# A graph layer on one core: layer 2 of the inner pairs with standing W2 and split operands, half of the window adds on GpSimd, and layer 1 of a pair part by part

### What is the reference?

```python
h = jnp.maximum(_layernorm(x, axis=-1), 0.0)                       # x: 6250 x 128
agg = segment_sum(edge_attr, receivers, num_segments=6250)         # edge_attr: 106250 x 128, receivers sorted
hid = relu(concatenate([agg, h], axis=1) @ W1 + b1)                # W1: 256 x 512
out = x + hid @ W2 + b2                                            # W2: 512 x 128
```

### What does the change do?

Layer 2 of the ten inner pairs is done the other way round: W2, split into `w2_hi` and `w2_lo`, is the standing operand, and the hidden values, split into `hid_hi` and `hid_lo`, are the moving one, 12 float32r matmuls of 512 columns for a pair (`layer2_split`). The result has features on the partitions; ScalarE copies it out with the bias added, and TensorE turns it back with four transposes one block later (`turn_out`), where VectorE adds it to x. For the split ScalarE writes each ReLU twice (`relu_split`), and VectorE subtracts (`rest_of_hidden`). In every second block the window adds go to GpSimd, which reads a copy of the turned sums that ScalarE makes (`add_sums` of GpSimd). Layer 1 of a pair is done part by part, both halves of part t together and behind all turns (`layer1_pair`). The ring of edge buffers and that of one-hot matrices have 6 places instead of 8; the load of W2 still stands between those of rounds 6 and 7, and the stores of pairs come one block later.

```diff
-RING = 8
-HOTS = 8
+RING = 6
+HOTS = 6
...
-        ended = blocks_of(g)[-1] + 3
+        ended = blocks_of(g)[-1] + (3 if g < ONES else 4)
...
+        bias_col = sb("bias_col", [P, HT + 1])
+        w2_hi = sb("w2_hi", [P, HT, F], F32R)
+        w2_lo = sb("w2_lo", [P, HT, F], F32R)
+        hid_lo = sb("hid_lo", [P, HT, 2 * BLOCK], F32R)
+        turned = sb("turned", [P, 3 * F])
+        outT = sb("outT", [P, 2 * BLOCK])
...
+        full = w1
+        hidden = xs[:, NB - 9:NB - 1, :].rearrange("p (t b) n -> p t (b n)", t=HT)
+        hidden_late = edges[:, 0:2, :].rearrange("p a n -> p (a n)")[:, 0:HT * 2 * BLOCK].rearrange("p (t n) -> p t n", t=HT)
...
+            def add_sums(k):
+
+                first, last = chunks_by(k - 1), chunks_by(k)
+                _, bases = nc.values_load_multi_w_load_instructions(
+                    base_tab[0:1, first:last], engines=[pool.engine], min_val=0, max_val=N - 1,
+                    skip_runtime_bounds_check_because="clamped when written")
+                pool.wait_ge(turned_copied, (k - EARLY) // 2)
+                pool.wait_ge(agg_added, first)
+                order = list(range(first, last, 2)) + list(range(first + 1, last, 2))
+                for n, c in enumerate(order):
+                    if c == first + 1:
+                        pool.wait_ge(agg_added, first + n)
+                    win = aggT[:, bass.ds(bases[c - first], W)]
+                    at = (c - first) * W
+                    nc.gpsimd.tensor_tensor(win, turned[:, at:at + W], win, ALU.add).then_inc(agg_added, 1)
...
-            for b in range(2, NB):
+            for b in range(2, EARLY + 4):
                 spread(b)
+            for k in range(EARLY + 2, NB):
+                if group1(k) is not None:
+                    if k + 2 < NB:
+                        spread(k + 2)
+                    add_sums(k)
+                    if k + 3 < NB:
+                        spread(k + 3)
...
+            def relu_split(n, s):
+
+                if n == ONES:
+                    act.wait_ge(w1_ready, 2)
+                for t in range(HT):
+                    act.wait_ge(hidden_summed, n * HT + t + 1)
+                    if t == 0:
+                        act.wait_ge(out_summed, n)
+                    if n > ONES or t >= 2:
+                        act.wait_ge(hidden_lo_ready, (n - ONES) * HT + t - 1)
+                    nc.scalar.activation(full[:, t % 2, :], hid_ps[t][:, :], ACT.Relu, bias=bias_col[:, t:t + 1])
+                    nc.scalar.activation(hid_hi[:, t, :], hid_ps[t][:, :], ACT.Relu,
+                                         bias=bias_col[:, t:t + 1]).then_inc(hidden_ready, 1)
+
+            def out_copy(n):
+                act.wait_ge(out_summed, n + 1)
+                nc.scalar.activation(outT[:, :], out_ps[:, :], ACT.Identity,
+                                     bias=bias_col[:, HT:HT + 1]).then_inc(outT_ready, 1)
...
+                    if k == EARLY + 1:
+                        act.wait_ge(w2_landed, 16)
+                        nc.scalar.activation(w2_hi[:, :, :], w2[:, :, :], ACT.Copy).then_inc(w2_hi_ready, 1)
+                    normalise(k + 2)
+                elif one is not None:
                     h_out(k)
                     copy_sums(k)
+                    round_agg(k - 1, chunks_by(k - 1), place(k - 1), group_of(k - 1))
+                    h_out(k + 1)
+                    n = len(ROUNDS[k]) * F
+                    act.wait_ge(sums_turned, k + 1)
+                    act.wait_ge(agg_added, chunks_by(k - 1))
+                    nc.scalar.activation(turned[:, 0:n], turn_ps[:, 0:n], ACT.Copy).then_inc(turned_copied, 1)
+                    relu_split(one, one)
+                else:
                     copy_sums(k)
+                    if k + 1 < NB:
+                        normalise(k + 1)
+                    round_agg(k - 1, chunks_by(k - 1), place(k - 1), group_of(k - 1))
+                    out_copy(two)
+                    if k + 2 < NB:
+                        normalise(k + 2)
...
+            def rest_of_hidden(n, t):
+                dve.wait_ge(hidden_ready, n * HT + t + 1)
+                nc.vector.tensor_tensor(hid_lo[:, t, :], full[:, t % 2, :], hid_hi[:, t, :].bitcast(F32),
+                                        ALU.subtract).then_inc(hidden_lo_ready, 1)
...
+                    if k <= ONES:
+                        add_b2(k - 1)
+                    if one is not None and one > ONES and k > EARLY + 1:
+                        finish(one - 1, one - 1)
+                else:
+                    if k + 2 < NB:
+                        stats(k + 2)
+                    builds = ROUNDS[k + 1] if k + 1 < NB else []
+                    for t in range(HT):
+                        rest_of_hidden(two, t)
+                        if t < len(builds):
+                            build(builds[t])
+                        if t == 2:
+                            rest_of_h(k)
+                    rest_of_agg(k - 1, k - 1, place(k - 1))
+                    if k == NB - 1:
+                        add_b2(NB - 2)
...
+                if k == EARLY + 1:
+                    finish(two, two)
+                    dve.wait_ge(w2_hi_ready, 1)
+                    nc.vector.tensor_tensor(w2_lo[:, :, :], w2[:, :, :], w2_hi[:, :, :].bitcast(F32),
+                                            ALU.subtract).then_inc(w2_ready, 1)
...
+            finish(NS - 2, NS - 2)
...
+            def layer1_pair(n):
+
+                here = slice(start_of(n), start_of(n) + 2 * BLOCK)
+                pe.wait_ge(hidden_ready, n * HT)
+                pe.wait_ge(hT_lo_ready, blocks_of(n)[-1] + 1)
+                for t in range(HT):
+                    to = slice(t * P, (t + 1) * P)
+                    for i, (wt, v) in enumerate(((w1_hi, hT_hi), (w1_hi, hT_lo), (w1_lo, hT_hi))):
+                        nc.tensor.matmul(hid_ps[t][:, :], wt[:, 1, to], v[:, here], start=(i == 0), stop=False)
+                    if t == 0:
+                        pe.wait_ge(agg_lo_ready, blocks_of(n)[-1] + 1)
+                    for i, (wt, v) in enumerate(((w1_hi, agg_hi), (w1_hi, agg_lo), (w1_lo, agg_hi))):
+                        ins = nc.tensor.matmul(hid_ps[t][:, :], wt[:, 0, to], v[:, :], start=False, stop=(i == 2))
+                    ins.then_inc(hidden_summed, 1)
...
+            def layer2_split(n):
+
+                pe.wait_ge(out_added, n)
+                for t in range(HT):
+                    pe.wait_ge(hidden_lo_ready, (n - ONES) * HT + t + 1)
+                    for i, (wt, v) in enumerate(((w2_hi, hid_hi), (w2_hi, hid_lo), (w2_lo, hid_hi))):
+                        ins = nc.tensor.matmul(out_ps[:, :], wt[:, t, :], v[:, t, :], start=(t == 0 and i == 0),
+                                               stop=(t == HT - 1 and i == 2))
+                ins.then_inc(out_summed, 1)
+
+            def turn_out(n):
+
+                pe.wait_ge(outT_ready, n - ONES + 1)
+                for j in range(2 * BLOCK // P):
+                    ins = nc.tensor.transpose(out_ps[:, j * F:(j + 1) * F], outT[:, j * P:(j + 1) * P], ident[:, :])
+                ins.then_inc(out_turned, 1)
...
+                elif one is not None:
+                    sum_rounds(k)
+                    if one != ONES:
+                        turn_out(one - 1)
+                    turn_sums(k)
+                    turn_x(k + 1)
+                    if one != ONES:
+                        layer1_pair(one)
+                    else:
+                        layer1_agg(one, one, blocks_of(one)[-1] + 1)
                 else:
                     sum_rounds(k)
                     if k == FLAG + 1:
                         pe.wait_ge(over_read, 1)
-                    if two is not None:
-                        layer2(two, two)
-                    if one is not None and one != ONES:
-                        layer1_h(one, one)
+                    if two == ONES:
+                        pe.wait_ge(w2_ready, 1)
+                    layer2_split(two)
                     turn_sums(k)
                     if k + 1 < NB:
                         turn_x(k + 1)
-                    if one is not None:
-                        layer1_agg(one, one, blocks_of(one)[-1] + 1)
                 if k == FLAG:
                     pe.wait_ge(overrun_ready, 4)
                     pe.wait_ge(out_added, group1(FLAG))
                     turn_column_a(5)
                     turn_columns_bc(5).then_inc(overrun_turned, 1)
             layer1_h(NS - 1, NS - 1)
+            turn_out(NS - 2)
             layer1_agg(NS - 1, NS - 1, NB)
             layer2(NS - 1, NS - 1)
```

More of the change, by code:

```diff
@@ L44, in graph_layer @@
     assert FULL % TILES == 0 and REST == KREST * GR and 0 < KREST <= P and 0 < CC <= P
-    assert NLAST <= P and NB % 2 == 1
+    assert RING == 6 and NLAST <= P and NB % 2 == 1
     LAST_CUT = NLAST // 16 * 16
@@ L157, in graph_layer @@
         b1_row = sb("b1_row", [HT, P])
-        b1_col = sb("b1_col", [P, HT])
```

(142 more changed lines are left out.)

### What did one profiled run look like?

How to read it: one execution, slowest core, us unless ns; L and a number is a source line. 1 busy time by engine, 2 the same in 40 slices (tenths; PEclk the granted TensorE clock), 3 DMA queues, 4 the chain that set the end, 5 groups by cost and what they waited for, 6 DMA issues and landing times.

```text
span 199.3 us, 6821 instructions
## 1 busy us (share of the span) xinstructions
PE 190.6 (96%) x2568; PEld 163.2 (82%) x2568; DVE 131.8 (66%) x582; ACT 86.5 (43%) x188; POOL 43.4 (22%) x119
## 2 busy tenths in 40 slices
PE   7897899998999999999999999999999999999994
PEld 5586789776797898898898898898897898898894
DVE  2865775666877677678568669588487388575221
ACT  3454526433624634623714714813813704823440
POOL 6592202202211202210220220221121121220000
PEclk9999999999999999999999999999999999999999
DMA  6999999999999999999999999999999995010011
GB/s 203 382 374 378 362 373 377 375 375 377 376 377 376 375 379 383 383 392 387 381 378 388 377 385 380 376 385 378 341 376 378 311 376 167 4 53 3 0 53 44
DMA packets 44628, 62.47 MB, mean 313 GB/s; under 512 B 1822, under 2 KB 44300, under 8 KB 44594
## 3 DMA queue, kind: packets, MB, share of 16 engines
q1 hardware_dynamic: 44264, 61.66, 87.2%
q10 hardware_dynamic: 330, 0.36, 0.5%
HBM read 58.81 MB, written 3.20 MB: 311 GB/s over the span
## 4 chain that ended last, share of the span: by engine, by line
PE 79%; DMA 15%; SPq 2%; DVE 1%; issue 1%; DVEq 0%
PE bank L867 21%; PE bank L938 20%; PE bank L907 17%; PE bank L917 15%; DMA edges<-in_edge_attr 15%; PE bank L882 3%; PE bank L891 2%; SPq L303 1%; SPq L297 1%; DVE aggT L623 1%; DVE w_lo L642 0%; PE bank L860 0%; SPq L306 0%; PE bank L837 0%; SPq L327 0%
## 5 line engine op out<-in xcount | busy, mean ns | idle before, releaser
L867 PE MATMUL bank<-edges,onehot 128*32 128x128 f32 x1656 | 52.2, 275 | 2.7 <-DMA edges<-in_edge_attr 1.6
L867 PEld LDWEIGHTS bank<-edges,onehot 128*32 128x32 f32 x1656 | 43.1, 110 | 10.2 <-issue 6.2
L623 DVE TENSOR_TENSOR aggT<-bank,aggT 128x32 f32 x277 | 35.7, 190 | 22.2 <-issue 10.2
L458 ACT ACTIVATE hidden<-bank,b_col 128x512 f32<-128x512 f32 (+2 forms) x56 | 34.2, 634 | 35.9 <-PE bank L917 35.8
L938 PE MATMUL bank<-w,hidden 128*128 128x128 f32 (+1 forms) x392 | 47.6, 278 | 0.0
L938 PEld LDWEIGHTS bank<-w,hidden 128*128 128x128 f32 (+1 forms) x392 | 45.1, 191 | 2.2 <-issue 2.0
L426 ACT ACTIVATE xn<-xs,shift,rstd 128x128 f32<-128x128 f32 (+1 forms) x49 | 21.5, 485 | 49.7 <-POOL shift L383 49.6
L375 POOL TENSOR_SCALAR var<-meanvar 128x2 f32<-128x2 f32 (+1 forms) x25 | 7.9, 317 | 127.4 <-DVE meanvar L559 127.4
L539 DVE TENSOR_TENSOR onehot<-relT,iota 128x384 f32<-128x384 f32 x69 | 34.6, 550 | 0.0
L917 PE MATMUL bank<-agg_hi,w_hi 128*128 128x512 f32 (+2 forms) x56 | 21.5, 385 | 1.4 <-DVE agg_lo L583 1.4
L907 PE MATMUL bank<-hT_hi,w_hi 128*128 128x512 f32 (+2 forms) x56 | 22.2, 396 | 0.3 <-DVE hT_lo L576 0.3
(11 more groups left out here) (104 smaller groups left out, 178.6 us busy)
## 6 DMA issues: line engine op xcount, KB each, us to landing
edges<-in_edge_attr SPq DMA_DIRECT2D x69, 768.0 KB, 10.9
xs<-in_x SPq DMA_DIRECT2D x21, 128.0 KB, 9.8
out_rows<-xs SPq DMA_DIRECT2D x10, 256.0 KB
w<-in_L_gnn_W SPq DMA_DIRECT2D x3, 256.0 KB, 10.5
out_rows<-xs SPq DMA_DIRECT2D x4, 128.0 KB
xs<-in_x SPq DMA_DIRECT2D x1, 256.0 KB, 5.8
hidden<-in_dst SPq DMA_DIRECT2D x1, 192.0 KB, 2.8
hidden<-in_dst ACTq DMA_DIRECT2D x1, 192.0 KB, 4.5
```

What stands on the lines that cost most here:

```text
L458: nc.scalar.activation(hidden[:, t, 0:cols], hidden_of(s, t), ACT.Relu, bias=b1_col[:, t:t + 1]).then_inc(hidden_ready, 1)
L623: nc.vector.tensor_tensor(win, turn_ps[:, at:at + W], win, ALU.add).then_inc(agg_added, 1)
L867: ins = nc.tensor.matmul(sums_ps[t * W:(t + 1) * W, cols], onehot[:, hots, e, :], edges[:, slot, e * F:(e + 1) * F], start=(g == 0), stop= ...
```

### What were the times without the change?

| | |
|---|---|
| median of 3 runs | 201.92 us (201.54 to 202.55) |
| the profiled execution | 201.16 us, span in the trace 199.3 us |
| TensorE (PE) busy | 190.6 us, 96% of the span |
| VectorE (DVE) busy | 131.8 us, 66% |
| ScalarE (ACT) busy | 86.5 us, 43% |
| GpSimd (POOL) busy | 43.4 us, 22% |
| chain that ended last | PE 79%, DMA 15% |
| HBM traffic | 62.47 MB, mean 313 GB/s, most slices 370 to 390 GB/s until about 160 us |
| granted TensorE clock | 1.00 |
| one window add on VectorE | 190 ns, 277 of them, 35.7 us |
| one ReLU out of PSUM on ScalarE | 634 ns, 56 of them |
| one load of a round | 768 KB, 10.9 us from issue to landing (median) |

### What was expected?

TensorE was taken as the bound in the steady part. From 201.9 us, 4.5 us saved over ten pairs and 3.0 us lost to waits gave 200.4 us, with a range of 197.0 to 205.0 us.

### What happened to the run time?

Run time went up by 0.91%.

The changed kernel takes 203.35 us (median of 6 runs, 202.97 to 205.39) against 201.63 us for the kernel before in the runs beside it; the ratio is 1.0091 with a 95% interval of 1.0065 to 1.0116. It is slower by 0.9%, where 0.7% faster was forecast. The profiled execution took 203.05 us, with a span of 201.2 us. Two of the six executions of the changed kernel had a mean granted TensorE clock of 0.992 and took 204.38 and 205.39 us; the four others, at 0.999 to 1.00, have a median of 203.19 us.

The account below looks back on a forecast made before the run.

Parts of the forecast that it names:

- the doubled ReLUs and the subtractions have a whole block to hide in: ScalarE's second ReLU writes and VectorE's subtractions between layers 1 and 2 of a pair: no time was charged for them.
- the window adds cost TensorE nothing new: Adding the turned edge sums into their windows, in GpSimd's blocks too: no added TensorE time was charged.
- the strongest way to the other side: GpSimd's 12 window adds a block at 0.5 us each: 0.5 us waiting a pair, about 205 us; slower had chance 0.31.
- The sum for a steady pair: TensorE's stream per pair: about 0.45 us saved, less some 0.3 us lost waiting for ScalarE's copy in odd blocks.
- The gain of layer 2 alone: Layer 2 of a pair: 32 matmuls of about 3.7 us replaced by 12 of 512 columns taking 2.8 us.
- the turn back and the wait for ScalarE's copy: Odd blocks: four turns back cost 0.45 us and cover that much of an estimated 0.75 us wait for the copy.
- Rings of 6 places: Edge loads: six edge buffers should still hold the transfers that a pair needs; no time was charged.

Follow-up runs that it names:

- the first four experiments: Changed kernel with check moved, 201.56 us; GpSimd's adds cut to one column, 202.91 us; both, 201.19 us; kernel before with rings of 6, 201.35 us.

### Why was the prediction wrong?

The change was forecast to win 1.5 us (201.9 to 200.4 us) and lost 1.7 us, 0.9% (203.35 against 201.63 us).

**The cause of the slowdown is one wait of VectorE, in one of 25 blocks.** The first step that failed is that the doubled ReLUs and the subtractions have a whole block to hide in, and so cost nothing. In 9 of the 10 pairs they hide. In block 19 VectorE stands 3.23 us in a wait for TensorE (a check for edges outside their window that the kernel makes only once), and the new subtractions stand behind it in the same queue; ScalarE then waits 4.10 us for the first of them, and layer 2 takes 4.25 us in place of 2.88 us. With only this check moved behind the second subtraction, the kernel took 201.56 us, a ratio of 1.0003 (0.9977 to 1.003) to the kernel before, in place of 1.0091 (1.0065 to 1.0116). The same wait stood in the kernel before, 2.86 us long, but nothing that TensorE needed stood behind it then, and the prediction passed over it. The change made VectorE's and ScalarE's queues part of the way from layer 1 to layer 2, and with that every old wait in them.

**GpSimd's adds were not free either.** The second step that failed is that the window adds cost TensorE nothing new. In the first pair they do: TensorE waits 0.95 us for GpSimd in block 6. With GpSimd's adds cut to one column of 32, and the check left where it was, the kernel took 202.91 us, a ratio of 1.0061 (1.0035 to 1.0086); at the same granted clock (0.999 to 1.00) it took 202.07 us against 203.19 us, so the other 31 columns cost about 1.1 us. The prediction had named this as the strongest way to the other side, and sized it wrong: adds of 0.5 us each, half a microsecond of waiting in every pair, and 205 us. An add took 0.25 us in the median (mean 0.38 us), and only the first pair paid.

**The sum for a steady pair was right.** It had 0.15 us won a pair. Measured by the distance of the two traces, 0.86 us at block 8 and 0.11 us at block 18, it is 0.15 us a pair. The gain of layer 2 alone was 0.8 us (2.88 us against 3.68 us), and 0.69 us went to the turn back and the wait for ScalarE's copy. This is a small gain on ten pairs, 1.5 us in the sum, and any single wait of that size undoes it. Not all ten pairs had it: with the check moved and the adds cut, which leaves part of the sums out, the ratio was 0.9965 (0.994 to 0.9989), or 200.45 against 201.09 us at a granted clock of 0.999 to 1.00. So with both losses gone the change wins some 0.7 us, half of what was forecast. The other half is not accounted for by a run; the traces show two places in it, the wait in block 7 and the last turn back, which takes 0.36 us where the changed kernel loses 0.4 us behind the turn of block 24.

**Why the first pair alone.** This is read from the trace and was not isolated by a run. From the turn of an odd block's sums to that of the next block's, a steady pair has 10.55 us (122.04 to 132.59 us), and GpSimd's adds end 10.15 us after the first of the two turns, just in time. The first pair has half of its layer 1 already behind it, done in block 4, and so has less room: with the adds cut to one column the two turns stand 9.12 us apart, while the full adds end 9.74 us after the first (49.69 to 59.43 us). Putting the adds ahead of GpSimd's other work, with the check moved, took TensorE's wait for GpSimd away and brought no gain that shows (ratio 1.002, 0.9988 to 1.0051): the normalisation then came late. The wait of 1.07 us in block 7 does not hang on the length of an add alone: with the check moved and the adds at one column it was still 1.06 us. VectorE's adds there stand behind the end of GpSimd's, behind two once-only reductions (0.38 and 0.54 us) that the kernel before has in the same block without a wait of TensorE, and behind 1.11 us of table reads. What part each has stays open.

**What cost nothing, as was forecast.** Rings of 6 places in the kernel before gave a ratio of 0.9996 (0.997 to 1.0022).

### What carries over to other kernels?

When a change puts an engine that was aside into the way between two matmul stages, walk its queue through the whole kernel and look at each wait that is already there, the once-only ones too: here a wait of VectorE that was free at 2.86 us became, at 3.23 us, a stall of the subtractions that now stood behind it. Lay two traces side by side at one place that recurs in every block: a steady gain of 0.15 us a pair and a single loss of 1.54 us look alike in the totals. And check the first and last turn of a loop by themselves: GpSimd's adds, which end 0.4 us before the turn that needs them in a steady pair, ended 0.95 us late in the shorter first one. Last, compare executions at the same granted clock: the cut of the adds is worth 0.3% by the ratios and 1.1 us at one clock.

### What did the runs show of the hardware?

Adds of GpSimd and tensor operations of VectorE slow each other. Two groups of six adds in the changed kernel, the first while VectorE builds one-hot matrices and subtracts, the second while VectorE stands in the wait of block 19:

```profile
126.95 3.30 POOL L418 TENSOR_TENSOR aggT<-turned,aggT 128x32 f32 x6 [0.83 <-issue]
...
155.93 1.27 POOL L418 TENSOR_TENSOR aggT<-turned,aggT 128x32 f32 x6 [0.83 <-issue]
```

The group takes 3.30 us beside VectorE's work and 1.27 us alone, and a one-hot build takes up to 610 ns in the changed kernel, against at most 559 ns before and at most 559 ns again with GpSimd's adds cut to one column. The Trainium skill, "SBUF — State Buffer", section "Who interferes with whom", says that a VectorE instruction with two SBUF inputs contends with a GpSimd instruction that reads SBUF; the two groups agree with it.

TensorE's clock is not the same in all executions. In the profile of the kernel with the check moved and GpSimd's adds cut to one column, TensorE waits 2.08 us for `agg_lo` of block 0 (the low part of its edge sums), and then runs for some microseconds at the lower of its two levels, 1.2 GHz, before it is back at 2.4 GHz. First the row of the wait in its timeline, then the busy time of TensorE by stretch, with granted clock, DMA share and GB/s:

```profile
20.90 0.55 PE L1036 MATMUL bank<-agg_hi,w_hi 128*128 128x256 f32 x1 [2.08 <-DVE agg_lo L665]
```

```profile
17.00:20.00 3.00, 1.83 (x32) 1.00 1.06 380
20.00:23.00 3.00, 2.10 (x10) 0.61 1.10 350
23.00:26.00 3.00, 3.00 (x57) 0.82 1.06 376
26.00:30.00 4.00, 4.00 (x64) 1.00 1.06 376
```

12 of the 31 executions of the kernel before that were timed beside the first four experiments have a mean granted clock of 0.990 to 0.991, and their median is 201.99 us against 201.09 us for the others. An effect of 0.4% has to be looked for among executions at one clock, and two traces are laid side by side by their absolute times only where both have the same clock.
